# The causal mask of an attention block: a matmul into PSUM in place of GpSimd's selects

**Profiler page.** How to read it: one execution, slowest core, us unless ns; L and a number is a source line. 1 busy time by engine, 2 the same in 40 slices (tenths; PEclk the granted TensorE clock), 3 DMA queues, 4 the chain that set the end, 5 groups by cost and what they waited for, 6 DMA issues and landing times. The chain is left out here.

```text
span 227.5 us, 4213 instructions
## 1 busy us (share of the span) xinstructions
PE 193.7 (85%) x1532; PEld 120.5 (53%) x1532; DVE 174.3 (77%) x334; ACT 122.2 (54%) x201; POOL 115.9 (51%) x197
## 2 busy tenths in 40 slices
PE   8398397777396878979899888999999999999992
PEld 3145185444393656657676745565554457554460
DVE  0897999999999687997957977846666684666762
ACT  2047557554476796986868977713333330333330
POOL 8117775555766267666664484524333342433341
PEclk9979979999978899999999999999999999999998
DMA  4892000000000000000000000000000002000002
GB/s 157 292 399 95 1 0 3 1 0 4 0 3 0 0 0 3 4 0 3 0 3 3 1 0 3 1 1 3 0 0 0 3 0 92 0 0 3 0 1 92
DMA packets 4200, 6.67 MB, mean 29 GB/s; under 512 B 1081, under 2 KB 3641, under 8 KB 4052
## 3 DMA queue, kind: packets, MB, share of 16 engines
q1 hardware_dynamic: 3748, 5.98, 7.1%
q10 hardware_dynamic: 432, 0.43, 0.6%
HBM read 5.36 MB, written 1.05 MB: 28 GB/s over the span
## 5 line engine op out<-in xcount | busy, mean ns | idle before, releaser
L382 POOL TENSOR_TENSOR work<-work 128x512 f16<-128x512 f32 (+1 forms) x26 | 30.1, 1158 | 53.5 <-ACT work L526 53.5
L535 ACT ACTIVATE work<-ps 128x512 f32<-128x512 f32 (+1 forms) x26 | 15.5, 595 | 48.2 <-PE ps L1033 48.2
L1033 PE MATMUL ps<-xh,w 128*128 128x512 f16 (+1 forms) x104 | 39.5, 380 | 0.0
L1033 PE MATMUL ps<-xl,w 128*128 128x512 f16 (+1 forms) x104 | 39.4, 379 | 0.0
L626 DVE TENSOR_REDUCE top<-ps 128x2 f32<-128x512 f32 (+1 forms) x48 | 31.6, 686 | 8.6 <-PE ps L906 8.3
L816 DVE SCALAR_TENSOR_TENSOR work<-work,ps 128x512 f32<-128x512 f32 (+1 forms) x26 | 17.8, 686 | 20.3 <-ACT work L535 20.3
L478 ACT ACTIVATE work<-ps 128x768 f32<-128x768 f32 x32 | 25.9, 812 | 10.5 <-PE ps L973 10.2
L350 POOL TENSOR_SCALAR_AFFINE_SELECT work<-work 128x512 f32<-128x512 f32 x32 | 19.7, 640 | 17.5 <-ACT work L478 17.5
L1071 PE MATMUL ps<-w,work 128*128 128x256 bf16 (+1 forms) x208 | 27.0, 273 | 0.4 <-POOL work L382 0.4
L849 PE MATMUL ps<-w_qkvg,work 128*128 128x512 f32 (+1 forms) x64 | 25.9, 539 | 0.9 <-ACT work L414 0.9
L1071 PEld LDWEIGHTS ps<-w,work 128*128 128x128 f16 (+1 forms) x208 | 18.4, 97 | 7.8 <-issue 4.8
(11 more groups left out here) (146 smaller groups left out, 353.9 us busy)
## 6 DMA issues: line engine op xcount, KB each, us to landing
w<-in_w SPq DMA_DIRECT2D x1, 1584.0 KB
out<-att SPq DMA_DIRECT2D x4, 256.0 KB, 2.3
w<-in_w SPq DMA_DIRECT2D x1, 832.0 KB
w_qkvg<-in_wqkvg SPq DMA_DIRECT2D x1, 776.0 KB, 8.3
xin<-in_x SPq DMA_DIRECT2D x1, 768.0 KB, 6.9
b_qkv<-in_bqkv ACTq DMA_DIRECT2D x1, 384.0 KB, 4.3
xin<-in_x SPq DMA_DIRECT2D x1, 256.0 KB, 5.2
w_o<-in_wo SPq DMA_DIRECT2D x1, 256.0 KB, 7.7
```

Of the source, the lines that this page charges most:

```text
L382: pool.tensor_tensor(hp[0:r, 1, v % 4, :], h32[0:r, v % 4, :], hp[0:r, 0, v % 4, :], ALU.subtract).then_inc(hl_done, 1)
L1033: mm = pe.matmul(ps[0:r, k0 + n, :], w_13[:, n, k, j * P:j * P + r], part[:, k, t0:t0 + HALF], start=(k == 0 and m == 0), stop=(k == KT2 - ...
```

**Old kernel.**

| | before |
|---|---|
| time, median of 3 runs | 228.97 us (228.66 to 229.11) |
| span of the profiled execution | 227.5 us |
| TensorE matmuls (PE) busy | 193.7 us (85%) |
| VectorE (DVE) busy | 174.3 us (77%) |
| ScalarE (ACT) busy | 122.2 us (54%) |
| GpSimd (POOL) busy | 115.9 us (51%) |
| GpSimd's selects, 32 of 128x512 | 19.7 us busy, 640 ns each |
| exponentials, 32 of 128x768 | 25.9 us busy, 812 ns each |
| score matmuls of `scores`, 128 | 244 ns median, pipelined |
| weighted-sum matmuls | 388 ns mean (256 columns), 273 ns (128 columns), float32 |

**Reference program.**

```python
q = apply_rope((xn @ Wq + bq).reshape(B, S, H, D)); k = ...; v = ...
scores = einsum('bshd,bthd->bhst', q, k) / sqrt(D)
causal = triu(ones((S, S), bool), k=1)
attn = softmax(where(causal, -inf, scores), axis=-1)
out = einsum('bhst,bthd->bshd', attn, v).reshape(B, S, E) @ Wo + bo
```

**Modification.** GpSimd's `select` and its semaphore are gone. In `scores`, ahead of the products, one matmul for each of the two heads writes the transposed mask (the 128x128 mask as the stationary operand, the identity as the moving one, repeated twice: 256 columns) into the two diagonal blocks of the head's bank. The products are then accumulated on it. The masked entries are -1e30 before the exponential, which makes them zero. `weighted` waits for the exponentials.

```diff
-            def select(u):
-
-                pool.wait_ge(exp_done, 2 * (u + 1))
-                for lo in (0, SEQ):
-                    w = p_t[:, (u // GROUPS) % 2, u % GROUPS, :, lo:lo + P]
-                    pool.affine_select(out=w, in_=w, compare_op=ALU.is_ge, fill=0.0, base=0,
-                                       pattern=[[0, GH], [1, P]], channel_multiplier=-1).then_inc(sel_done, 1)
-
...
             for u in range(UNITS_A):
-                select(u)
                 if u + AHEAD < UNITS_A:
                     maxima(u + AHEAD)
...
                     norms(w // 8)
+                if w == 0:
+                    pe.wait_ge(late_in, 16 * 6)
+                for i in range(2):
+                    pe.matmul(ps[:, k0 + i, :].rearrange("p (s c) -> p s c", s=2)[:, :, 0:P], mask[:, :],
+                              id_b[:, :].unsqueeze(1).to_broadcast([P, 2, P]), start=True, stop=False, skip_group_check=True)
                 for s, (lo, hi) in enumerate(((0, SEQ), (SEQ, SEQ + P))):
...
-                                       q_st[0:STACK, h, k_from:(b + 1) * SEQ], start=(s == 0), stop=True,
+                                       q_st[0:STACK, h, k_from:(b + 1) * SEQ], start=False, stop=True,
...
-                pe.wait_ge(sel_done, 2 * (u + 1))
+                pe.wait_ge(exp_done, 2 * (u + 1))
```

More of the change, by code:

```diff
@@ L191, in moe_attention_block @@
         exp_done = sem("exp_done")
-        sel_done = sem("sel_done")
         ot_ready = sem("ot_ready")
```

**Effect.** Run time went up by 0.58%.

| | before | after |
|---|---|---|
| time, median | 228.81 us (228.52 to 229.11, 4 runs) | 230.26 us (230.02 to 230.33, 4 runs) |
| profiled execution: span, and its own time where known | 227.5 us | 228.2 us, 230.02 us |
| attention: first transposed maxima to first expert matmul | 77.84 to 133.13: 55.29 us | 77.32 to 133.90: 56.58 us |

The ratio is 1.0058, with a 95% interval of 1.0044 to 1.0072: the change costs 1.45 us. In the two traces attention is 1.29 us longer. The expert stage has its old length: from its first matmul to the end of the span 94.4 us before and 94.3 after.

A forecast was written before the change was run, and what follows sets the result against it. No engine was taken as full in attention: TensorE and VectorE wait for each other in turn. 7.5 us added, 4.5 absorbed and 1 removed gave 2 us more: 231.0 us, range 229.2 to 232.8.

The forecast's parts named there:

- the forecast side: Whole kernel: slower, given 0.75; within 0.2% was given 0.13, faster by over 0.2% 0.12.
- The mask matmuls add 7 to 8 us of TensorE, about 4.5 of which are absorbed: Attention: two 256-column matmuls for each of 32 head pairs add 7 to 8 us; TensorE's waits absorb perhaps 4.5.
- Its working: Attention: four matmuls of a pair take 0.50 us, so two masks cost at most 0.25, nearer 0.22.
- The place: Attention: TensorE's 6.6 us of waits for VectorE before maxima, by the weight loads, can take perhaps 4.5 us.
- The selects' removal takes 1 us off the path: Attention: 32 GpSimd selects of 0.62 us go; about 1 us leaves the path.
- the two waits for selects: Late in attention: weighted sums waited for a select only twice, 1.3 us in total.
- VectorE's shorter steps: Attention: 128x64 steps took 0.63 us beside selects, otherwise 0.22; some eight delays, 3 us, only where VectorE bounds.
- The expert stage is only shifted: Expert stage, behind attention: keeps its length and only shifts.
- strongest way to the other side: Attention: VectorE some 3 us shorter, nearly all masks fit idle time, select waits vanish: about 228.0 us; faster given 0.12.

**Why the prediction was nearly right, and which terms were off.**

The measured time, 230.26 us, lies in the range of 229.2 to 232.8 that the prediction gave around 231.0, on the forecast side: 2 us more were forecast, and 1.45 measured. The main cause of the loss is TensorE's added work, of which TensorE's idle time took in only a part: in attention, the mask matmuls lengthened the stage by 2.11 us when they were added to the kernel before with its selects kept (the whole kernel took 231.27 us against 229.1). The rest is 1.63 us that the selects' removal gave back, and 0.81 us of a collision that it set off.

- **The mask matmuls add 7 to 8 us of TensorE, about 4.5 of which are absorbed.** The price held: a pair took 0.22 us, 64 matmuls about 7.0. Its working was lucky. It halved the 0.50 us that four score matmuls have on record, but two of the four have half the columns, and the record holds the tail of the last (the next matmul started 0.34 us behind the first of such a four); the two errors cancelled. Absorbed were 4.9 us with the selects kept (7.0 less 2.11) and 4.2 without them (7.0 less the 2.78 by which the stage grew from 52.99 to 55.77 us). The place was right too: with selects and additions the same, TensorE's weight loads waited 5.6 us for VectorE to free banks of maxima without the masks, and 1.6 us with them.
- **The selects' removal takes 1 us off the path.** This term was mis-sized. With the masks in place and the additions of the output bias held late, the removal shortened the stage by 1.63 us, from 57.40 to 55.77; without masks by 2.30 us. The prediction counted the two waits for selects, and named VectorE's shorter steps but gave them nothing in the sum. Ahead of both waits the removal gave 1.43 us without masks, with TensorE's work unchanged. Of these, 0.95 us came where TensorE waited for VectorE, whose busy time in the stage fell from 45.50 to 41.09 us. The other 0.48 us came at a wait that the prediction did not have: once, at 83.8 us, TensorE stood 0.75 us for GpSimd to split a group's row maxima, a step that GpSimd reached only behind a pair of selects. With masks the gain ahead of both waits was 1.04 us, 0.77 and 0.27 by the same division.
- **What GpSimd does next.** The prediction had no term for it, and this step failed. The additions of the output bias wait for nothing of attention; GpSimd's order alone holds them, and the selects ahead of them had kept them to 133.7 us. They ran at 125.4 us in the changed kernel, beside VectorE's gate steps (small steps of 128x64 that choose each token's experts), of which several went from 0.22 to as much as 0.65 us and delayed the softmax's division, which TensorE needs. Holding the additions back to the last exponential shortened the stage by 0.81 us (56.58 to 55.77), and the kernel to 229.8 us against 230.3 on the same chip, where the intervals of the two ratios overlap.
- **The expert stage is only shifted.** This held: 94.4 and 94.3 us.

So the sum of the prediction, 7.5 less 4.5 less 1, was 2.0; the traces give 2.11 less 1.63 plus 0.81, which is 1.29 us, and the times 1.45. That the sum came this near is in part luck: the missed collision and the underrated relief partly cancelled.

The forecast's strongest way to the other side was that VectorE's relief of some 3 us lets nearly all of the masks fit, at 228.0 us. The relief was there, 3.3 us by VectorE's busy time in the same 56 us, but it made no room for the masks: 4.2 of their 7.0 us were absorbed without the selects, and 4.9 with them. With masks TensorE was itself the pace, and VectorE's wait for it rose from 8.0 to 12.9 us.

The Trainium skill, SBUF — State Buffer, section "Who interferes with whom", has a rule for which VectorE steps suffer: an instruction with two SBUF inputs contends with a GpSimd instruction that reads SBUF, and a `tensor_reduce` never does. The traces agree: beside the additions, steps of 128x64 with two SBUF inputs took 0.30 to 0.81 us in place of 0.22, while a reduction in their midst stayed at 0.22 us, and the division, which reads PSUM and one small tile, took 0.76 us where it took 0.75 with the additions held back.

**What to carry to other kernels.**

Before work is moved off an engine that does not set the pace, look at what stands behind it in that engine's order: later work that waits for nothing will run earlier, and here it cost 0.81 us of the stage by slowing another engine; one wait undid that. Work there that others wait for counts as well: the split of the maxima, done 1.6 us earlier, ended a wait that had cost 0.48 us. Work that is added to an engine with idle time costs the part that its waits can't take, and a second addition can cost more than the first: here 2.78 us for one set of mask matmuls, 4.25 for another. An engine's busy time in a stretch is not its room; its waits, and how they shrink when work is added, say more.

**What the runs showed of the hardware that was not expected.**

- GpSimd's instructions lengthen VectorE's steps of 128x64 with two SBUF inputs: from 0.22 us to between 0.30 and 0.81 us beside additions of 0.69 us each (eight in 5.54 us). VectorE's reductions from PSUM did not change: 686 ns mean before, 685 after.
- The delay did not come from the selects alone, and not only steps with two SBUF inputs had it. With the selects GpSimd ran late, so that its other work fell beside VectorE too: the first gate step, which has one SBUF input, took 1.00 us beside a squaring of weights of 1.04 us, and 0.18 us in the changed kernel, where that squaring had ended 0.8 us before the step began.
